# An eight-core recurrent block: the first chunk's normalization, transposes and weight loads in another order, with eight unread products

## What was changed

In the first chunk only: every block is its own set (deviation, reciprocal), and the negated scaled mean moves from VectorE to GpSimd, ahead of each normalization. The normalized blocks go to `y`, unused so far in the chunk, so no block waits for a buffer. GpSimd normalizes blocks 0 to 4 before it issues any ring load; load 0 waits for the tokens of block 6, loads 1 and 2 come ahead of blocks 6 and 7 and after the tokens of block 7, loads 3 to 6 after block 7. ScalarE evicts block b behind the deviation of block b+3. TensorE transposes block 4 ahead of the first group, blocks 5, 6 and 7 behind it, with two banks for each in turn; behind the transposes of each of blocks 1 to 4 it runs two products of 512 columns into a bank that the first group then starts anew.

```diff
--- before.py
+++ after.py
@@ -58,7 +58,6 @@
 
 TAILS = {last: tail_steps(last) for last in (False, True)}
 
-LN_FIRST = ((0, 1), (1, 3), (3, 5), (5, 7), (7, 8))
 LN_SETS = ((0, 3), (3, 4), (4, 5), (5, 6), (6, 7), (7, 8))
 
 A_ORDER = [(k, j, h) for h in range(2) for j in range(2) for k in "ug"]
@@ -172,6 +171,7 @@
     p_t = sem("p_t")
 
     g_id = sem("g_id")
+    g_nm = sem("g_nm")
     g_xtn = sem("g_xtn")
 
     v_ms = sem("v_ms")
@@ -242,7 +242,10 @@
         s = b if c == 0 else (NB * (c - 1) + b) % N_XT
         return xt[:, s * D:(s + 1) * D]
 
-    def normal(b):
+    def normal(c, b):
+
+        if c == 0:
+            return y[:, b * D:(b + 1) * D]
         return xtn[:, (b % N_XTN) * D:(b % N_XTN + 1) * D]
 
     def wslot(c, m):
@@ -276,13 +279,15 @@
         if b < 4:
             lo = 4 + 2 * (b % 2)
             return banks[:, lo:lo + 2]
-        return banks[:, 1:4:2]
+        lo = 1 + 4 * (b % 2)
+        return banks[:, lo:lo + 3:2]
 
     def ln_set(c, b):
 
-        sets = LN_SETS if c else LN_FIRST
-        n = [lo <= b < hi for lo, hi in sets].index(True) + 1
-        return n if c == 0 else len(LN_FIRST) + len(LN_SETS) * (c - 1) + n
+        if c == 0:
+            return b + 1
+        n = [lo <= b < hi for lo, hi in LN_SETS].index(True) + 1
+        return NB + len(LN_SETS) * (c - 1) + n
 
     def xn_landed(e, c, h):
 
@@ -329,15 +334,18 @@
         def transpose_first(b):
 
             normalized(e, 0, b)
-            if b >= 5:
-                e.wait_ge(a_ev, b)
-            elif b >= 2:
+            if b >= 2:
                 e.wait_ge(a_ev, b - 1)
             for j in range(ND):
                 mm = e.matmul(first_banks(b)[:, j // 4, j % 4, :],
-                              normal(b)[:, j * 128:(j + 1) * 128], ident[:, :],
+                              normal(0, b)[:, j * 128:(j + 1) * 128], ident[:, :],
                               start=True, stop=True)
             mm.then_inc(p_t, 1)
+
+        def warm(n):
+
+            for _ in range(n):
+                e.matmul(psum[0][:, :HT], ident[:, :], normal(0, 0)[:, :HT], start=True, stop=True)
 
         def transpose(c, n, b):
 
@@ -345,14 +353,16 @@
             banks_free(c, n)
             for j in range(ND):
                 mm = e.matmul(psum[n % 4][:, j * 128:(j + 1) * 128],
-                              normal(b)[:, j * 128:(j + 1) * 128], ident[:, :],
+                              normal(c + 1, b)[:, j * 128:(j + 1) * 128], ident[:, :],
                               start=True, stop=True)
                 if j % 4 == 3:
                     mm.then_inc(p, 1)
 
         e.wait_ge(g_id, 2)
-        for b in range(4):
+        for b in range(5):
             transpose_first(b)
+            if b >= 1:
+                warm(2)
         for c in range(NCH):
             for kind, j, h in A_ORDER:
                 if j == 0 and kind == "u":
@@ -361,11 +371,9 @@
 
                     first = 2 * j + (kind == "g")
                     if first == 1:
-                        transpose_first(4)
+                        transpose_first(5)
                     elif first == 2:
-                        transpose_first(5)
                         transpose_first(6)
-                    elif first == 3:
                         transpose_first(7)
                 group(c, 2 * j + (kind == "g"), "wi" if kind == "u" else "wg", j, h,
                       lambda k, h: xnv(c, k, h * HT, HT), None)
@@ -399,6 +407,10 @@
 
 
     def vector_program(e):
+        def reciprocal_first(b):
+            e.wait_ge(a_sd, b + 1)
+            e.reciprocal(rstd[:, b:b + 1], sd[:, b:b + 1]).then_inc(v_rs, 1)
+
         def stats(c, b):
 
             i = NB * c + b
@@ -409,10 +421,15 @@
             for k in range(2):
                 e.bn_stats(st[:, 6 * k:6 * k + 6], tokens(c, b)[:, k * 512:(k + 1) * 512]
                            ).then_inc(v_bs, 1)
-            if c > 0:
+            if c == 0 and b > 0:
+                reciprocal_first(b - 1)
+            elif c > 0:
 
                 e.wait_ge(a_sd, ln_set(c - 1, b))
-                e.wait_ge(v_ln, ln_set(c - 1, b))
+                if c == 1:
+                    e.wait_ge(g_nm, b + 1)
+                else:
+                    e.wait_ge(v_ln, ln_set(c - 1, b) - NB)
             e.wait_ge(v_bs, 2 * i + 2)
             e.bn_aggr(mv[:, 2 * b:2 * b + 2], st).then_inc(v_mv, 1)
 
@@ -420,9 +437,8 @@
 
             e.wait_ge(v_mv, NB * c + hi)
             e.wait_ge(a_sd, ln_set(c, lo))
-            if c > 0:
-                for b in range(lo, hi):
-                    normalized(e, c - 1, b)
+            for b in range(lo, hi):
+                normalized(e, c - 1, b)
             e.reciprocal(rstd[:, lo:hi], sd[:, lo:hi]).then_inc(v_rs, 1)
             e.wait_ge(v_rs, ln_set(c, lo))
             e.scalar_tensor_tensor(nmr[:, lo:hi], mv[:, 2 * lo:2 * hi:2], -1.0,
@@ -509,14 +525,9 @@
         e.memset(hist[:], 0.0).then_inc(v_ms, 1)
         e.memset(xn_tiles(0, 0, ND, 15, 1), 0.0).then_inc(v_ms, 1)
         e.wait_ge(v_ms, 5)
-
-        due = []
         for b in range(NB):
             stats(0, b)
-            if due:
-                scales(0, *due.pop())
-            due += [t for t in LN_FIRST if t[1] == b + 1]
-        scales(0, *due.pop())
+        reciprocal_first(NB - 1)
         for c in range(NCH):
             last = c + 1 == NCH
             for j in range(NH):
@@ -553,12 +564,10 @@
 
     def scalar_program(e):
         def normalize(c, b):
-            e.wait_ge(v_ln, ln_set(c, b))
+            e.wait_ge(v_ln, ln_set(c, b) - NB)
             if b >= N_XTN:
                 e.wait_ge(p, NG * (c - 1) + pair_done(p_t_of(c - 1, "t", b - N_XTN)))
-            else:
-                e.wait_ge(p_t, NB)
-            e.activation(normal(b), tokens(c, b), AF.Identity,
+            e.activation(normal(c, b), tokens(c, b), AF.Identity,
                          bias=nmr[:, b:b + 1], scale=rstd[:, b:b + 1]
                          ).then_inc(a_xtn, 1)
 
@@ -718,13 +727,12 @@
         e.activation(bg_h, cv[:, 84:96], AF.Copy, scale=0.5).then_inc(a_c, 1)
         e.activation(omu, cv[:, 96:112], AF.Copy, scale=-1.0, bias=1.0).then_inc(a_c, 1)
         e.wait_ge(a_c, 4)
-        for lo, hi in LN_FIRST:
-            deviation(0, lo, hi)
-            for b in range(lo - 2, hi - 2):
-                if b >= 0:
-                    evict_first(b)
-        evict_first(NB - 2)
-        evict_first(NB - 1)
+        for b in range(NB):
+            deviation(0, b, b + 1)
+            if b >= 3:
+                evict_first(b - 3)
+        for b in range(NB - 3, NB):
+            evict_first(b)
         for c in range(NCH):
             last = c + 1 == NCH
             for j in range(NH):
@@ -771,27 +779,42 @@
                         channel_multiplier=1).then_inc(g_id, 1)
 
         def normalize_first(b):
-            e.wait_ge(v_ln, ln_set(0, b))
-            if b >= N_XTN:
-                e.wait_ge(p_t, b - N_XTN + 1)
-            e.tensor_scalar(normal(b), tokens(0, b), rstd[:, b:b + 1], nmr[:, b:b + 1],
+            e.wait_ge(v_rs, b + 1)
+            e.tensor_scalar(nmr[:, b:b + 1], mv[:, 2 * b:2 * b + 1], rstd[:, b:b + 1], -1.0,
+                            ALU.mult, ALU.mult).then_inc(g_nm, 1)
+            e.wait_ge(g_nm, b + 1)
+            e.tensor_scalar(normal(0, b), tokens(0, b), rstd[:, b:b + 1], nmr[:, b:b + 1],
                             ALU.mult, ALU.add).then_inc(g_xtn, 1)
 
+        def first_weights(m):
+            nm, j, _ = WORDER[m]
+            e.dma_start(wview(0, nm, j), w_in[nm].ap()[j * 128:(j + 1) * 128, :]
+                        ).then_inc(d_w[m], 16)
+
+
+        for b in range(NB):
+            if b == 5:
+                e.wait_ge(d_f[6], 16)
+                first_weights(0)
+            elif b > 5:
+                e.wait_ge(d_f[7], 16)
+                first_weights(b - 5)
+            normalize_first(b)
+        for m in range(3, RING):
+            first_weights(m)
         for c in range(NCH):
             for m, (nm, j, _) in enumerate(WORDER):
                 i = NW * c + m
                 s = wslot(c, m)
-                if c == 0 and m < 5:
-
-                    e.wait_ge(d_f[(0, 2, 4, 6, 7)[m]], 16)
-                if i >= RING:
-                    cb_, mb = divmod(i - RING, NW)
-                    n = WORDER[mb][2]
-                    if mb >= NKEPT:
-                        n = p_t_of(cb_, *n)
-                    e.wait_ge(p, NG * cb_ + pair_done(n))
-                    if cb_ == 0 and mb < NKEPT:
-                        e.wait_ge(d_s[s], landed(mb, RING))
+                if i < RING:
+                    continue
+                cb_, mb = divmod(i - RING, NW)
+                n = WORDER[mb][2]
+                if mb >= NKEPT:
+                    n = p_t_of(cb_, *n)
+                e.wait_ge(p, NG * cb_ + pair_done(n))
+                if cb_ == 0 and mb < NKEPT:
+                    e.wait_ge(d_s[s], landed(mb, RING))
```

(4 more changed lines are left out.)

## The computation

```python
xn = layernorm(x)                                  # over the 1024 channels
# first branch
gate = xn @ Wg.T;  u = xn @ Wi.T                   # 1024 -> 1536
y    = causal_conv4(u) + conv_b                    # one filter for each channel
ig   = sigmoid(y @ lru_Wi.T + lru_bi)
rg   = sigmoid(y @ lru_Wg.T + lru_bg)
alpha = exp(-8 * softplus(lam) * rg)
h[t] = alpha[t] * h[t-1] + sqrt(1 - alpha[t]**2 + 1e-6) * ig[t] * y[t]
a    = (gelu(gate) * h) @ Wo.T                     # 1536 -> 1024
# second branch, xp = xn shifted by one token
r = sigmoid((mu_r*xn + (1-mu_r)*xp) @ W_r.T)
k = relu((mu_k*xn + (1-mu_k)*xp) @ W_k.T) ** 2
out = x + a + r * (k @ W_v.T)
```

## The kernel as it stood

| | us |
|---|---|
| median of 3 runs | 1373.59 (1373.5 to 1375.36) |
| the profiled execution, its own time | 1372.92 |
| its span, slowest of 8 cores | 1371.4 |
| spans of the 8 cores | 1369.3 to 1371.4 |

### One profiled run, no edit

The page is one execution under the profiler, slowest core; times in us unless marked ns, Lnnn a source line. Parts: engine busy times, 40 slices in busy tenths (PEclk is TensorE's granted clock), DMA queues, the critical chain, the costliest instruction groups (busy, mean ns, idle before and its releaser), DMA issues.

```text
span 1371.4 us, 18533 instructions; the slowest of 8 cores (1369.3 to 1371.4 us)
## 1 busy us (share of the span) xinstructions
PE 1345.8 (98%) x6400; PEld 617.7 (45%) x6400; DVE 726.8 (53%) x695; ACT 756.8 (55%) x811; POOL 181.0 (13%) x334
## 2 busy tenths in 40 slices
PE   3999999999999999999999999999999999999999
PEld 2444444444444444444444444444444444444444
DVE  4664177754286227774437614767444740576633
ACT  2756578744175567683436557876434655778300
POOL 4111110111011110111111111101111111101110
PEclk9999999999999999999999999999999999999999
DMA  9788977679662322248874232235876223223574
GB/s 222 141 190 173 181 151 153 144 133 184 176 176 78 102 71 81 63 62 157 189 187 136 78 100 81 70 66 82 155 184 187 77 81 103 71 81 51 84 134 128
DMA packets 57594, 170.08 MB, mean 124 GB/s; under 512 B 7712, under 2 KB 7712, under 8 KB 57504
## 3 DMA queue, kind: packets, MB, share of 16 engines
q0 software_dynamic: 35328, 100.68, 38.2%
q1 hardware_dynamic: 22176, 68.22, 15.6%
HBM read 181.46 MB, written 34.60 MB: 158 GB/s over the span
## 4 chain that ended last, share of the span: by engine, by line
PE 98%; DMA 1%; SPq 0%; issue 0%; ACT 0%; POOL 0%; DVE 0%; ACTq 0%; POOLq 0%; DVEq 0%
PE pb L324 97%; DMA xa<-xt 1%; PE pb L347 1%; PE pb L337 0%; SPq L850 0%; POOL xtn L777 0%; ACT xn L574 0%; ACT xn L571 0%; DVE xa L504 0%; SPq L848 0%; POOL ring L801 0%; ACTq L567 0%; DVEq L503 0%; POOLq L774 0%; POOLq L786 0%
## 5 line engine op out<-in xcount | busy, mean ns | idle before, releaser
L324 PE MATMUL pb<-y,ring 128*128 128x512 bf16 x2304 | 497.9, 379 | 0.0
L324 PEld LDWEIGHTS pb<-y,ring 128*128 128x128 bf16 x2304 | 225.4, 98 | 271.8
L324 PE MATMUL pb<-xn,ring 128*128 128x512 bf16 x1536 | 335.2, 381 | 1.4 <-ACT xn L571 1.4
L324 PEld LDWEIGHTS pb<-xn,ring 128*128 128x128 bf16 x1536 | 150.6, 98 | 183.5 <-issue 4.4
L324 PE MATMUL pb<-xs,ring 128*128 128x512 bf16 x1024 | 226.2, 379 | 0.0
L449 DVE SCALAR_TENSOR_TENSOR tmp<-u,cv,tmp 128x1024 f32<-128x1024 bf16 x96 | 123.3, 1284 | 118.0 <-ACT tmp L630 112.9
L324 PE MATMUL pb<-gg,ring 128*128 128x512 bf16 x768 | 170.0, 379 | 0.0
L324 PEld LDWEIGHTS pb<-xs,ring 128*128 128x128 bf16 x1024 | 100.2, 98 | 120.8
L439 DVE SCALAR_TENSOR_TENSOR xs<-xn,cv,sh 128x1024 bf16<-128x1024 bf16 x32 | 41.1, 1284 | 207.1 <-ACT sh L609 207.1
L625 ACT ACTIVATE u<-pb 128x1024 bf16<-128x1024 f32 x48 | 49.2, 1025 | 165.9 <-PE pb L324 165.9
L467 DVE TENSOR_TENSOR_SCAN tmp<-al,sc,tmp 128x1024 f32<-128x1024 f32 x48 | 112.8, 2351 | 7.5 <-DVE tmp L463 6.2
(11 more groups left out here) (73 smaller groups left out, 1029.9 us busy)
## 6 DMA issues: line engine op xcount, KB each, us to landing
xa<-x SPq DMA_DIRECT2D x32, 512.0 KB, 10.4
out<-xa SPq DMA_DIRECT2D x31, 512.0 KB, 6.1
xt_sb<-xt SPq DMA_DIRECT2D x27, 512.0 KB, 7.1
ring<-lwi_s POOLq DMA_DIRECT2D x36, 384.0 KB, 3.4
ring<-lwg_s POOLq DMA_DIRECT2D x36, 384.0 KB, 3.4
ring<-wo POOLq DMA_DIRECT2D x32, 384.0 KB, 7.4
ring<-wi_s POOLq DMA_DIRECT2D x36, 256.0 KB, 3.3
ring<-wg_s POOLq DMA_DIRECT2D x36, 256.0 KB, 3.0
```

The lines of the kernel that those rows point to most:

```text
L324: mm = e.matmul(psum[n % 4][:, h * HT:(h + 1) * HT], w[:, k * 128:(k + 1) * 128], moving(k, h), start=(k == 0), stop=(k == nk - 1))
```

## Timing with the edit

About level: a run takes 0.17% less time than it did.

| | before | after |
|---|---|---|
| median of 11 and of 12 runs, us | 1373.59 (1373.09 to 1375.36) | 1371.49 (1369.95 to 1372.79) |
| ratio of times, 95% interval | | 0.9983 (0.9975 to 0.9991) |
| profiled execution, its own time | 1372.92 | 1371.78 |
| spans of its 8 cores | 1369.3 to 1371.4 | 1366.7 to 1370.2 |

The account below looks back on a forecast made before the run. TensorE, through the fourth group's start, bounds the end: first group at 22 us, then three groups, three transposes and 0.5 us of waits put the fourth at about 29.8 instead of 36.30, gaining 6.5 us: 1367.1 us, range 1364.5 to 1371.0.

Parts of the forecast that it names:

- its sign: Whole kernel: faster by over 0.2% at chance 0.84, within 0.2% at 0.11, slower at 0.05.
- this group's start moves the end: TensorE, busy for 98% of the span: hardly waits once the fourth group runs, so that group's start moves the end.
- three groups of 1.75 us, three transposes of 0.6 us and some 0.5 us of weight waits: TensorE from the first group, put at 22 us, to the fourth group, put at about 29.8 us.
- the term of 0.5 us: TensorE between first and fourth group: waits for weights cost only some 0.5 us.
- loads paced by GpSimd every 2 us: Ring loads: their pacing by GpSimd every 2 us could take another part of the gain; no size given.
- its strongest way to slower: Late ring loads: first lands near 29 us, next three follow at 3 us; fourth group near 38, time 1375.3; slower 0.05.
- The gain of the fourth group: TensorE: fourth group starts at about 29.8 instead of 36.30 us, a gain of 6.5 us.
- the base: Start of the fourth group in the kernel before, taken as 36.30 us, from which the gain was counted.
- the fastest landing seen, 2.1 us: First ring load: issued near 18 to 19 us; with the fastest landing of 2.1 us, first group put at 22 us.
- the first group run nearly at full speed: TensorE's first group: with unread products filling the gaps, nearly full speed, 1.75 us; a cold one could cost up to 1.8 us.

## Review

### Why the prediction was right in its sign and wrong in its size

**What holds.** The prediction said that TensorE hardly waits once the fourth group of eight products runs, so that this group's start moves the end. In the profiled executions it started 3.1 us earlier on the median core (35.6 to 32.5 us), and over the runs that core's span became 3.1 us shorter. The sign was right.

**The main cause of the small gain.** The fourth group now waits for its weights: the fourth load into the ring landed at 32.5 us on the median core, where in the kernel before it had landed at 25.9, long ahead of need. The new order puts all normalizations of blocks 0 to 4 ahead of the first load on GpSimd. That load is issued at 18.9 us, after a stretch in which the DMA engines moved next to nothing (on one core a share of 0.02 from 18 to 20 us), and the next three follow 2.2 to 2.3 us apart between further normalizations. They landed at 23.0 us and then 3.15 us apart (9.45 us for three). Issuing the four together ahead of block 4 brought the fourth landing to 28.1 us and the time from 1371.5 to 1369.9.

**The step that failed.** From the first group to the fourth the forecast took "three groups of 1.75 us, three transposes of 0.6 us and some 0.5 us of weight waits". It went by 7.8 us for them (the terms add up to 7.55). The step that failed is the term of 0.5 us, by which the loads were no limit. The first group to the fourth took 9.4 us, the pace of the loads. In the changed kernel itself part of the excess stands in the first group, which ran at half speed on six cores (3.2 to 3.6 us for 1.75), and part in waits of up to 2.4 us for the second to fourth loads. But with twelve more products that kept the clock, the first group took 1.89 us on all cores, those waits grew to 1.9 to 3.7 us, and the fourth group started no earlier, at 33.0. The forecast had named loads paced by GpSimd every 2 us as a further cost, and its strongest way to slower had loads that land 3 us apart behind stores; neither was in the sum.

**Where the rest went.** The gain of the fourth group was put at 6.5 us and was 3.1. Of the 3.4 us between them, 1.6 are that stretch (9.4 for 7.8), 1.1 the later start of the first group (23.1 for 22), and 0.7 the base: the sum set out from the core whose fourth group started last, at 36.30, where the median core stood at 35.6.

**The first group's start.** It was put at 22 us by the fastest landing seen, 2.1 us. The first load was issued at 18.9, as forecast, but landed 4.1 us later on the median core, so the group started at 23.1. Between the end of the issue on the slowest core (21.71) and the landing (25.02) lie 3.3 us; on the eight cores it is 3.2 to 3.7 us. The Trainium skill, "DMA: Bandwidth & Descriptors", section "Anatomy of one DMA — SWDGE (gpsimd) path", gives a transfer issued there 2.0 us plus its bytes at 436 GB/s, from which 3.2 us is an estimate for 512 KB; the trace agrees.

**The unread products.** The forecast had the first group run nearly at full speed. It took 3.2 to 3.6 us on six of eight cores. With the eight products the transposes of block 4 ran at full speed on all cores (0.61 us, against 1.01 without the products) and those of block 3 on two. But then TensorE waited 2.6 to 3.1 us for the first load, and on those six cores the granted clock fell to 0.50, which is 1.2 GHz. The Trainium skill, "TensorE: Matmul & The Clock Gate", section "HAM oscillation — how this bites in real kernels", describes such a loss of the clock in a wait for a transfer; the trace agrees on six cores, in waits shorter than those of the section's example. Why the other two kept the clock in waits of 2.6 and 2.7 us is not shown. The error cost nothing here: without the eight products the kernel took 1371.1 us, with twelve more that kept the clock 1371.5, since the loads took up whatever the clock gave. Only with the four loads issued together did the clock count: there, twelve more products brought 1369.9 to 1367.7 us, and the median core's span from 1366.4 to 1365.1.

**The slowest core.** The sum was made on one core's trace, but the metric takes the slowest of eight. Its lead over the median core grew from 1.2 to 2.1 us (means over the runs), so 3.1 us on the median core became 2.1 to 2.2 in the metric. In the profiled run the slowest core was the one whose tokens of block 4 came last: its statistics of that block began at 16.32 us, where those of the others began at 13.60 to 14.91, and its first load was issued at 21.01, where the others issued theirs at 18.29 to 19.73.

```profile
16.32 1.29 DVE L422 BATCH_NORM_STATS2 bst<-xa 128x6 f32<-128x512 f32 x2 [1.31 <-DMA xa<-xt]
```

The new order puts the first load behind the normalization of block 4, so on that core the delay of block 4 went into all landings. That this is why the lead grew over the runs is argued from one execution and not tested.

**What stays open.** Why the loads landed 3.15 us apart when issued 2.2 apart. On the median core the time from issue to landing grew from 4.1 us for the first to 6.8 us for the fourth. Holding back the stores brought the fourth landing 0.8 us earlier. The next three loads, issued within 1.7 us behind the fourth, may add to the later gaps, but not to the first: on seven of eight cores the second load had landed before they were issued (26.1 and 26.2 us on the median core), and it had come 3.1 us behind the first.

### What to carry to other kernels

When work is reordered to bring a start forward, go through every input of the work behind it and give each a landing time: here the tokens came earlier, and the weights, until then early enough for TensorE not to wait for them, became the limit. Look for stretches in which the DMA engines do nothing while a queue's issuer is busy with arithmetic; a load that waits behind arithmetic on its issuing engine is late by design. Products that keep the clock are worth something only where TensorE's own time is the limit; here twelve of them gained nothing while the loads were late, and 2.2 us once the loads came early. Try them after the waits are gone, and lay them in the last long wait before the work that they are for.

### What the runs showed of the hardware that was not expected

The granted clock's column does not tell half speed at a kernel's start. Without the unread products, core 0 had 1.00 in the stretch from 24 to 26 us, in which its first group began at 446 ns for each product:

```profile
24.00:26.00 2.00, 0.87 (x3) 0.34 (x4) 0.00 (x0) 0.10 (x1) 1.81 (x3) 1.00 0.81 101
```

With the products, core 0 showed 0.50 for a group that took as long (3.41 us). In these traces the column falls only after TensorE has once run at full speed; before that, the time of one product tells (446 ns against 218).

Four loads of 512 KB issued back to back, 0.5 to 0.7 us apart, landed 2.0 us apart on the median core (22.1 to 28.1 us for the four); the same loads issued 2.2 us apart, with arithmetic between them and more loads right behind, landed 3.15 us apart.
